# Attention's steps between the gate and up products

### What is the reference?

```python
# x: (4, 2048, 4096); 32 heads, 8 key/value heads, head size 128, inner size 11008
xn = layernorm(x)
q, k, v = rope(xn @ Wq), rope(xn @ Wk), xn @ Wv      # each k, v head serves 4 q heads
s = softmax(causal(q @ k.T / sqrt(128))) @ v @ Wo
h = silu((xn @ w_gate.T) * s_gate) * ((xn @ w_up.T) * s_up)
g = silu((h @ w_down.T) * s_down)
return x + s * g
```

### Which lines change?

The attention stage is gone. One head goes into each of 32 of the 43 gate and up pairs (from the second on, with one pair left out after every fourth head): behind each of the pair's 14 products TensorE does the weighted matmuls of the step before and the scores of the next. There is one pair of score banks, one probability buffer and one pair of accumulator banks; the group of eight steps comes before the group of four. Gate's and up's products use the other four banks, and the block sums use four slots up to the end of down's stage. Gate's activations run after up's copies, and h is formed one job later in single buffers. The context goes to HBM as units of the operand ring, and output reads units 43 to 58 from there; the first two blocks of output's weights are loaded in two parts. VectorE's order of work within q's jobs changes as well.

```diff
+        def bank_no(i):
+            return (i - 7 * J_GU) % 4 if 7 * J_GU <= i < 7 * J_D else i % 8
+        def sum_slot(m):
+            return m % 4 if m < 5 * J_D else m % 7
...
+        STREAM = [(h, g, jp) for h in range(NH) for g in (1, 0) for jp in pairs(g)]
+        def host(h):
+            return 1 + h + h // 4
+        def slot_of(n):
+            return 14 * host(n // 12) - 1 + n % 12 + (1 if n % 12 >= 8 else 0)
+        STEP = {slot_of(n): n for n in range(NPAIR)}
...
@@ block.gpsimd
+                if J in (J_O, J_O + 1):
+                    eng.dma_start(raw(J)[:, 0:6144], src[:, 0:6144]).then_inc(raw_in[J % 2], 16)
...
+            def raw_rest(J):
+                eng.wait_ge(p_out[J % 2], 16 * 40)
+                eng.dma_start(raw(J)[:, 6144:8192], wo[J - J_O, :, 6144:8192]).then_inc(wo_t[J % 2], 16)
...
             for J in range(J_D, J_O):
+                if J == J_O - 1:
+                    for k in range(4):
+                        eng.wait_ge(S["pe_prod"], 7 * J + k + 1)
+                        h_load(k, 52, 2)
+                        h_load(k, 54, 5)
                 raw_load(J + 2)
...
+            raw_rest(J_O)
+            for k in range(4, 7):
+                eng.wait_ge(S["pe_prod"], 7 * (J_O - 1) + k + 1)
+                h_load(k, 52, 2)
+                h_load(k, 54, 5)
+            raw_rest(J_O + 1)
@@ block.tensor
+            def attend(at):
+                if at - 2 in GROUP_END:
+                    turn(GROUP_END[at - 2])
+                if at - 1 in STEP:
+                    weighted(STEP[at - 1])
+                if at in STEP:
+                    scores(STEP[at])
...
                 mm.then_inc(S["pe_prod"], 1)
+                if J_GU <= J < J_D:
+                    attend(7 * (J - J_GU) + k)
@@ block.scalar
+            for J in range(J_GU, J_D):
+                at = 7 * (J - J_GU)
+                attend(at)
+                copy(J, 0)
+                attend(at + 1)
+                attend(at + 2)
+                copy(J, 1)
+                attend(at + 3)
+                copy(J, 2)
+                attend(at + 4)
+                attend(at + 5)
+                attend(at + 6)
+                if kind(J) == "U":
+                    gates(J - 1)
@@ block.vector
+            for J in range(J_GU, J_D):
+                at = 7 * (J - J_GU)
+                attend(at)
+                if kind(J) == "G" and J > J_GU:
+                    h_post(J - 1)
+                sums(J, 3)
+                attend(at + 1)
+                sums(J, 4)
+                attend(at + 2)
+                sums(J + 1, 0)
+                c_21(J)
+                attend(at + 3)
+                c_12(J)
+                attend(at + 4)
+                c_1(J)
+                attend(at + 5)
+                sums(J + 1, 1)
+                c_11(J)
+                attend(at + 6)
+                sums(J + 1, 2)
+                c_22(J)
...
+            for k in range(1, 5):
+                sums(J_O, k)
```

More of the change, by code:

```diff
@@ L33 @@
 NJ = J_O + 16
-LAG = 4
 KB = 512
@@ L144, in bank, with pbank, before_in_bank, before_in_slot @@
             return PS[:, i * 512:(i + 1) * 512]
+        def bank_no(i):
+            return (i - 7 * J_GU) % 4 if 7 * J_GU <= i < 7 * J_D else i % 8
+        def pbank(J, k):
+            return bank(bank_no(7 * J + k))
+        def before_in_bank(i):
+            older = [m for m in range(max(0, i - 16), i) if bank_no(m) == bank_no(i)]
+            return older[-1] if older else -1
+        def sum_slot(m):
+            return m % 4 if m < 5 * J_D else m % 7
+        def before_in_slot(m):
+            older = [n for n in range(max(0, m - 8), m) if sum_slot(n) == sum_slot(m)]
+            return older[-1] if older else -1
         def raw(J):
@@ L180, in gact, with hb, cb @@
             return MISC[:, (2 * a + t) * 512:(2 * a + t + 1) * 512]
-        def hb(p, k):
-            return tail(2 * k + p % 2)
+        def hb(k):
+            return tail(2 * k)
+        def cb(k):
+            return tail(2 * k + 1)
         HPOS = {(1, 1): 0, (0, 0): 1, (1, 0): 2, (0, 1): 3}
@@ L197, in masked @@
             return g == 0 or jp >= 4
-        STREAM = [(h, g, jp) for h in range(NH) for g in range(2) for jp in pairs(g)]
+        STREAM = [(h, g, jp) for h in range(NH) for g in (1, 0) for jp in pairs(g)]
         NPAIR = len(STREAM)
         def pair_no(h, g, jp):
-            return 12 * h + (jp if g == 0 else 4 + jp)
+            return 12 * h + (8 + jp if g == 0 else jp)
         def masks_upto(h, g, jp):
[L206 to L212, removed]
@@ new lines, in host @@
+        def host(h):
+            return 1 + h + h // 4
+        def slot_of(n):
+            return 14 * host(n // 12) - 1 + n % 12 + (1 if n % 12 >= 8 else 0)
+        HEAD_AT = {host(h): h for h in range(NH)}
+        STEP = {slot_of(n): n for n in range(NPAIR)}
+        GROUP_END = {slot_of(n): 2 * (n // 12) + (1 if n % 12 == 11 else 0) for n in range(NPAIR) if n % 12 in (7, 11)}
+        kbuf = SUMS[:, 4 * 2048:5 * 2048]
+        pt = SUMS[:, 6 * 2048:6 * 2048 + 1024].rearrange("p (c q) -> p c q", q=512)
@@ new lines, in build_nc, with key @@
+        cq = SUMS[:, 6 * 2048 + 1024:6 * 2048 + 1536]
+        vbuf = AT.rearrange("p (j c) -> p j c", c=130)
+        recip = stats[:, 0:4]
+        accs = PS[:, 3072:4096].rearrange("p (i c) -> p i c", c=256)
+        ctr = PSb[:, 6144:8192].rearrange("p (i c) -> p i c", c=512)[:, :, 320:448]
+        def key(j):
+            o = (j // 2) * 128 + (0 if j % 2 else 1024)
+            return kbuf[:, o:o + 128]
+        def qbuf(h):
+            return SUMS[:, 5 * 2048 + (h % 2) * 1024:5 * 2048 + (h % 2 + 1) * 1024]
@@ L328, in _ @@
                     eng.wait_ge(h_out[1], 16 * 21)
-                if s < 4 and 1 <= q <= 7:
+                    eng.wait_ge(c_out[0], 16 * 8)
+                    eng.wait_ge(c_out[1], 16 * 8)
+                if 1 <= q <= 7:
                     for p0, n in NEXT[s + 1]:
                         h_load(q - 1, p0, n)
+            raw_rest(J_O)
[4 more added lines that the diff above has]
+            raw_rest(J_O + 1)
             for J in range(J_O + 2, NJ):
@@ L371, in _, with kv_load, q_load @@
                     eng.dma_start(q_hbm[2 * J + a, :, t * 512:(t + 1) * 512], tail(4 + b)).then_inc(q_out[b], 16)
+            def kv_load(kvh):
+                eng.dma_start(kbuf, k_hbm[kvh, :, :]).then_inc(S["kv_in"], 16)
+                eng.dma_start(vbuf[:, :, 0:128],
+                              v_hbm[kvh, :, :].rearrange("p (j d) -> p j d", d=128)).then_inc(S["kv_in"], 16)
+            def q_load(h):
+                eng.dma_start(qbuf(h), q_hbm[h, :, :]).then_inc(q_in[h % 2], 16)
+            for k in range(3):
+                eng.wait_ge(k_out[k], 16 * (11 if k < 2 else 10))
+                eng.wait_ge(v_out[k], 16 * (11 if k < 2 else 10))
+            for k in range(4):
+                eng.wait_ge(q_out[k], 16 * NQ)
+            kv_load(0)
+            q_load(0)
+            q_load(1)
             for p in range(NP):
@@ L374, in _ @@
                 eng.dma_start(h_hbm[p, :, :].rearrange("p (k j) -> p k j", j=512),
-                              RG.rearrange("p (k r) -> p k r", r=REG)[:, :, 16 * KB + (p % 2) * 512:16 * KB + (p % 2) * 512 + 512]
+                              RG.rearrange("p (k r) -> p k r", r=REG)[:, :, 16 * KB:16 * KB + 512]
                               ).then_inc(h_out[p % 2], 16)
+                if p in HEAD_AT:
+                    h = HEAD_AT[p]
+                    if h + 2 < NH:
+                        eng.wait_ge(S["pe_sc"], 12 * (h + 1))
+                        q_load(h + 2)
+                    if h % 4 == 3 and h + 1 < NH:
+                        eng.wait_ge(S["pe_pv"], 12 * (h + 1))
+                        kv_load((h + 1) // 4)
+                    if h % 2 == 1:
+                        c = h // 2
+                        eng.wait_ge(S["dv_cs"], 5 * (c + 1))
+                        eng.dma_start(c_hbm[c, :, :].rearrange("p (k j) -> p k j", j=512),
+                                      RG.rearrange("p (k r) -> p k r", r=REG)[:, :, 16 * KB + 512:16 * KB + 1024]
+                                      ).then_inc(c_out[c % 2], 16)
             def p_load(J):
@@ L401, in _ @@
                     p_load(J + 2)
[L402 to L419, removed]
             def xf_load(J, b):
@@ L499, in _, with scores @@
                 k_rows(i)
+            def scores(n):
+                h, g, jp = STREAM[n]
+                ql = skip(g, jp)
+                if n == 0:
+                    eng.wait_ge(S["ac_e"], 3 * J_GU)
+                    eng.wait_ge(S["dv_c"], 8 * J_GU)
+                else:
+                    eng.wait_ge(S["ac_exp"], n)
+                if n % 12 == 0:
+                    eng.wait_ge(q_in[h % 2], 16 * (h // 2 + 1))
+                if n % 48 == 0:
+                    eng.wait_ge(S["kv_in"], 32 * (h // 4 + 1))
+                for m in range(2):
```

(227 more changed lines are left out.)

230 lines of the change are left out of this document (51 added, 179 removed).

### What did one profiled run look like?

One profiled execution on the slowest core, in us unless ns is written; L12 is line 12 of the kernel. 1 busy time (PEld: TensorE's weight loads), 2 busy tenths in 40 slices (PEclk: granted clock), 3 DMA queues, 4 the chain that ended last, 5 costly groups with the idle time before them and its releaser, 6 DMA issues.

```text
span 4801.1 us, 66679 instructions; the slowest of 8 cores (4790.3 to 4801.1 us)
## 1 busy us (share of the span) xinstructions
PE 4687.8 (98%) x23920; PEld 2219.4 (46%) x23920; DVE 2912.5 (61%) x4441; ACT 930.3 (19%) x1409; POOL 169.0 (4%) x283
## 2 busy tenths in 40 slices
PE   5999999999999999999999999999999999899999
PEld 3444444444444444444444444444444444665444
DVE  5421788755555555555555555677777876555666
ACT  3300000111111111111111111321111124886000
POOL 0000000000000000000000000100001000000000
PEclk8999999999999999999999999999999999999999
DMA  8822355555555555555555555979888776212886
GB/s 143 132 50 49 67 110 109 108 106 109 103 111 102 110 102 111 102 110 102 110 102 110 102 111 113 226 175 215 198 201 212 188 176 158 55 44 63 196 196 167
DMA packets 185455, 606.66 MB, mean 126 GB/s; under 512 B 46736, under 2 KB 105872, under 8 KB 157744
## 3 DMA queue, kind: packets, MB, share of 16 engines
q0 software_dynamic: 43536, 410.67, 49.1%
q1 hardware_dynamic: 141600, 191.73, 12.2%
HBM read 858.59 MB, written 114.95 MB: 203 GB/s over the span
## 4 chain that ended last, share of the span: by engine, by line
PE 92%; ACT 3%; DMA 2%; DVE 1%; issue 1%; another core or an unknown queue 1%; ACTq 0%; SPq 0%; DVEq 0%; POOLq 0%
PE PS L523 79%; PE PS L473 4%; PE PS L484 4%; ACT RG L728 3%; PE PS L565 2%; PE PS L586 1%; DMA MISC<-q_hbm 1%; DMA p_hbm<-RAW 0%; DVE bnst L744 0%; DMA RAW<-wd 0%; DMA RG<-h_hbm 0%; DMA RAW<-p_hbm 0%; ACT RG L636 0%; PE PS L459 0%
## 5 line engine op out<-in xcount | busy, mean ns | idle before, releaser
L523 PE MATMUL PS<-RG,SUMS 128*128 128x512 bf16 x12880 | 2813.4, 379 | 6.3 <-DMA RG<-h_hbm 5.5
L523 PEld LDWEIGHTS PS<-RG,SUMS 128*128 128x128 bf16 x12880 | 1259.7, 98 | 1527.3 <-issue 9.4
L523 PE MATMUL PS<-RG,RAW 128*128 128x512 bf16 x5152 | 1146.0, 379 | 4.5 <-DVE RG L816 4.5
L523 PEld LDWEIGHTS PS<-RG,RAW 128*128 128x128 bf16 x5152 | 504.6, 98 | 613.8 <-issue 7.2
L794 DVE TENSOR_TENSOR SUMS<-RAW 128x2048 bf16<-128x2048 bf16 (+2 forms) x198 | 202.9, 1025 | 477.6 <-DMA RAW<-wg 228.7
L681 ACT ACTIVATE EA<-PS 128x512 f32<-128x512 f32 x198 | 117.6, 594 | 1528.7 <-PE PS L523 1470.8
L902 DVE TENSOR_TENSOR EA<-PS,EA 128x512 f32<-128x512 f32 x198 | 136.3, 688 | 364.4 <-ACT EA L685 364.2
L906 DVE TENSOR_TENSOR EA<-EA 128x512 f32<-128x512 f32 x198 | 136.6, 690 | 319.2 <-ACT EA L687 319.0
L728 ACT ACTIVATE RG<-PS 128x1024 bf16<-128x1024 f32 (+3 forms) x384 | 294.0, 809 | 53.8 <-PE PS L565 52.9
L685 ACT ACTIVATE EA<-PS 128x512 f32<-128x512 f32 x198 | 118.1, 597 | 918.2 <-PE PS L523 903.8
L925 DVE TENSOR_TENSOR EA<-PS,EA 128x512 f32<-128x512 f32 x198 | 136.3, 688 | 137.9 <-PE PS L523 137.9
(11 more groups left out here) (85 smaller groups left out, 2530.5 us busy)
## 6 DMA issues: line engine op xcount, KB each, us to landing
RAW<-wg POOLq DMA_DIRECT2D x43, 2048.0 KB, 16.0
RAW<-wu POOLq DMA_DIRECT2D x43, 2048.0 KB, 16.1
RAW<-wd POOLq DMA_DIRECT2D x64, 1152.0 KB, 12.0
p_hbm<-RAW SPq DMA_DIRECT2D x80, 512.0 KB, 4.6
h_hbm<-RG SPq DMA_DIRECT2D x43, 896.0 KB, 4.3
RAW<-wq POOLq DMA_DIRECT2D x16, 2048.0 KB, 16.2
RAW<-p_hbm SPq DMA_DIRECT2D x64, 512.0 KB, 10.1
RAW<-wo POOLq DMA_DIRECT2D x16, 2048.0 KB, 16.4
```

The costliest lines, as they stand in the source:

```text
L523: mm = eng.matmul(bank((7 * J + k) % 8), lhs[:, c * 128:(c + 1) * 128], opnd(k, u), start=(c == 0), stop=(c == nchunk(J) - 1))
```

### How fast was the old version?

| | |
|---|---|
| time, median of 3 runs | 4800.14 us |
| profiled execution | 4802.6 us |
| its span, slowest core | 4801.1 us |
| TensorE busy | 4687.8 us (98%) |
| VectorE busy | 2912.5 us (61%) |
| ScalarE busy | 930.3 us (19%) |
| attention, first score matmul to first output product | 4053.1 to 4409.2 us |
| one exponential of 128x1024 | 1022 ns |
| 2,048 KB of output's weights, issue to landing | 17.3 us |
| 1,152 KB of down's operands, issue to landing, median | 15.7 us |

### What did the forecast say?

The prediction took TensorE to bound the kernel. Removing the 357 us stage, less 270 us of matmuls, 10 us at the boundary and 10 us of misses, gave 67 us less, 4733 us; range 4708 to 4795 us.

### What happened to the run time?

Run time went down by 1.1%.

The median of 10 runs of the changed kernel is 5008.64 us, beside 5109.1 us for the kernel before. In six of the ten runs of either kernel the cores of one die, or of both, were granted a lower clock and the time is longer, so the kernels are compared by the other four. Their ratio is 0.9892 (95% interval 0.9844 to 0.9939), so the change makes the kernel faster by 1.1%. Three of the four lie at 4738.48 to 4739.98 us, against 4799.89 to 4802.36 us for the kernel before, which is about 61 us or 1.3%; the fourth took 4776.58 us, with granted clocks of 0.985 to 0.990 on cores 0 to 3. The profiled execution took 4739.98 us.

What follows compares the result with a forecast made beforehand.

Steps and rivals of the forecast that it cites:

- 8.4 us a head: Attention's matmuls between gate and up products: 3.9 us scores, 4.1 us weighted matmuls, 0.4 us transposes; 270 us for 32 heads.
- ScalarE, busy 297.85 of the 357 us: In the old attention stage: ScalarE fills 297.85 of 357 us, TensorE idles and its granted clock is 0.98.
- The one product of room: Behind gate and up products: each step has one product, 3.45 us, to pass exponential (1.02 us) and mask on VectorE.
- Four product banks: Gate and up products: four banks leave three products between writing and overwriting.
- The rival: Serial chain in 384 attention steps: 0.45 us lost each, 173 us, about 4896 us; slower by over 2% had chance 0.08.
- The step that failed: Boundary before output: weights and some 6 MB of operands share the queue, first weights' tail behind next block; 10 us waiting.
- the 10 us for missed steps: Attention steps behind gate and up products: 10 us added for occasional misses, as VectorE has room.

### Why was the prediction right on the stage and wrong on the boundary?

**The main cause: attention's steps take only their matmuls' time behind the products.** The kernel before took 4800 us and the changed one 4739 us. As a stage of its own, attention took 356.1 us for 270 us of TensorE's work (3,328 matmuls, 0.44 us for two 512-column ones and 0.45 us for eight 129-column ones). Behind gate's and up's products the same matmuls lengthened that part of the kernel by 269.3 us. The 87 us between are the gain; 26 us of it are lost again at the boundary between down and output. The forecast said 8.4 us a head and 270 us for 32 heads, and that step held to 1 us. The Trainium skill's page "TensorE: Matmul & The Clock Gate", section "Wait — 56ns, not 53.3ns?", gives 55.6 and 215.7 ns from start to start at full clock for 128 and 512 columns; this case's trace agrees, with 56 ns for 129 columns and 216 ns for 512.

**Where the 87 us had gone was named too narrowly.** The forecast pointed to ScalarE, busy 297.85 of the 357 us. With half of each exponential left out the kernel before took 4768.36 us and the stage 323.1 us, so 33 of the 87 us hang on the exponential's length. The rest stays with the exponential halved: some 21 us in the stage's first 67, with a granted clock of 0.90, and some 29 us in the 240 us after. Of these the trace shows 13.8 us as idle time, 11.2 us of it transposes that wait for VectorE's normalized context; what the rest hangs on is open. Sitting behind products removes all of it at once, which an exponential twice as fast would not.

**The one product of room was enough.** The forecast set aside 10 us for steps in which a single score pair, probability buffer and accumulator make TensorE wait; between 976 and 3279 us the trace shows no such wait. Four product banks and four sum slots cost nothing visible either. With each exponential done twice (311 us more on ScalarE) the kernel took 4754.33 us, with 10.8 us of TensorE's waits in 32, one in each head's first step, where a table load of 1.28 us stands before the exponential. The rival, 0.45 us lost in each of 384 steps and 4896 us, is far off.

**The step that failed is the boundary between down and output, put at 10 us of TensorE's waiting.** It cost 26 us: one wait of 23.05 us and 2.8 us for the next 16 matmuls at a granted clock of 0.53. The mechanism had been named: the changed kernel loads output's first weights in two parts, and the second, their last quarter, stands behind operands and the next block in one queue. What was mis-sized is the term: the 10 us stand in the forecast without a sum of the bytes ahead of that quarter, which were 3.7 MB of operands and 1.5 MB of the next block. The quarter was issued at 4321.4 us, after a store had freed its place, and the sum over it began at 4345.3 us. Without the last seven units of operands, some 6.4 MB in all and 3.7 MB of them ahead of the quarter, the wait was 9.4 us and the kernel took 4725.57 us. So about 14 of the 23 us belong to those bytes: the quarter went out 4.8 us sooner, and the sum over it began 15.6 us after its issue and not 23.9 us. With the first weights loaded whole as well, 4.4 to 5.1 us were left on the four cores that kept the full clock (4714.1 to 4718.1 us), the time for a sum behind down's last results on VectorE. With the weights whole and the bytes kept, 12.0 us of idle time stayed on the slowest core, and 17.0 us once output's first loads of x had been moved ahead of down's last store as well. The Trainium skill's page "DMA: Bandwidth & Descriptors", section "Two DMAs through the same engine are not ordered", says that within one queue of a DMA engine descriptors start in order but are pipelined. The 3.7 MB that stood ahead of the quarter, and with it the 8 us by which it was in flight longer, agree with that.

**The sum.** The forecast was 67 us less, 4733 us. The boundary took 16 us more than allowed (26 for 10), steps in which TensorE waits took 10 us less (none for 10), and down's stage gave 2 us: 67 - 16 + 10 + 2 = 63. The spans differ by 63.0 us, and the times of the executions at full clock by about 61 us. The total came near partly by luck, since two errors cancel: the 10 us for missed steps were not needed and covered most of the 16 us that the boundary took beyond its 10.

### What carries over to other kernels?

A stage that runs on short dependent steps (scores, exponential, mask, weighted sum) can lose a quarter of its time (87 of 356 us here) with ScalarE busy 83% of it and no engine full; laid one step at a time behind long products of a stage that TensorE bounds, it cost its matmuls and nothing else here, with single buffers, since a product of 3.45 us outlasts the chain of a step. Price such a stage by the start-to-start distance of its matmuls, and look for the bill at the place the stage used to cover: here it had hidden the loading of the next stage's first weights. At a boundary add up all bytes queued ahead of the tile that is needed first (5.2 MB here), and look whether filling the gap starts the next stage before its own loads are in.

### What did the hardware show beyond that?

Removing a wait made the kernel slower. With output's first weights whole, TensorE idled 12.0 and not 23.05 us, yet the kernel took 4774.13 to 4793.83 us and not 4739: output's jobs followed each other by 27.2 us on average and not 24.2, since every job's loads hang on the stores of the job before and came late in each. The first loads of x went out at 4346.1 us, 12 us after output's third product had begun (4334.35 us); in the changed kernel they go out at 4342.1 us, 11 us before it (4353.15 us), because TensorE is still waiting. Issuing them at 4321.5 us ended the slow cycle, at 4736.92 us.

In the slow cycle a weight load goes out 4 us before the first small loads of x and of down's result (4405.9 and 4409.5 us in one job); in the changed kernel it goes out 16 us before them (4409.2 and 4425.0 us). The stores of the result and these small loads took nearly twice as long to land in the slow cycle, although the core moved less (51.47 beside 59.00 MB from 4400 to 4700 us). Operation, count, KB each and median us from issue to landing, the slow cycle first, then the changed kernel:

```profile
out_T<-RG SPq DMA_DIRECT2D x44, 256.0 KB, 8.6
RG<-x_ownT SPq DMA_DIRECT2D x44, 256.0 KB, 8.6
MISC<-p_hbm SPq DMA_DIRECT2D x44, 128.0 KB, 9.0
```
```profile
RG<-x_ownT SPq DMA_DIRECT2D x52, 256.0 KB, 4.6
out_T<-RG SPq DMA_DIRECT2D x49, 256.0 KB, 4.5
MISC<-p_hbm SPq DMA_DIRECT2D x52, 128.0 KB, 5.2
```

So the likeliest reason why the late state keeps itself up is that weight loads and these small transfers fall together; no run moved the weight loads by themselves, and this stays open.

The alternation of exponential and gate activations brought table loads of 1.28 us on ScalarE, 65 for these two, where the kernel before has one in attention and one beside the gates; ScalarE's busy time grew from 930.3 to 1016.5 us. They lie behind products and cost TensorE nothing.
